# A decoder layer on eight cores: where the last attention group is transposed, where packed weights are loaded and decoded

## What was changed

- The second tile's transposes of the last two groups go into a bank of the scores; the output projection waits for each tile's copy by itself.
- The decoding of chunks 0 and 1 moves into step 7, that of chunk 2 behind the last copies of the tail.
- The packed gate and up weights are loaded in two halves, the first into the region of the context; the packed down weights are loaded as soon as the last transposes are done, their scales behind the attention.
- GpSimd takes the power for the last aggregates ahead of the first unit's low part, and the second unit's low part behind both gates; the low parts of the down weights are made a group at a time.

```diff
+    sim16 = sim[1][:].bitcast(F16)
+    def oT_bank(u, t):
+        return sim16 if t == 1 and u >= S - 2 else tr16
 def transpose_o(u, t, attend, bank_used):
-            if t == 1:
+            if t == 1 and u == S - 2:
+                pe.wait_ge(s_rel, 4 * S)
+            elif t == 1 and u == S - 1:
+                pe.wait_ge(s_oT, TT * u)
+            elif t == 1:
                 pe.wait_ge(s_oT, TT * u + 1)
...
-                    ins = nc.tensor.transpose(tr16[:, j * P:(j + 1) * P], o_n[:, t, part, h * DV:(h + 1) * DV],
-                                              ident16[:])
+                    ins = nc.tensor.transpose(oT_bank(u, t)[:, j * P:(j + 1) * P],
+                                              o_n[:, t, part, h * DV:(h + 1) * DV], ident16[:])
 def project_out(u, gap):
-            pe.wait_ge(s_oT, TT * u + 2)
...
             for t in range(TT):
+                pe.wait_ge(s_oT, TT * u + t + 1)
 def tail(gap):                                   # GpSimd
             scale_gate(u, 1)
+            aggregate_rsqrt(a, 0)
             gap(0)
-            aggregate_rsqrt(a, 0)
             aggregate_rsqrt(a, 1)
 def step(s, gap=no_gap):                         # VectorE
                 aggregate_scale(u, 1)
+            gap(0)
             sum_squares(s, 0)
 def last(gap):
             s, a, u = S - 1, S - 2, S - 3
+            gap(5)
             sum_squares(s, 1)
 def tail(gap):                                   # VectorE
             copy_oT(u, 0)
+            copy_oT(u, 1)
             aggregate_sums(a, 1)
-            copy_oT(u, 1)
             aggregate_norm(a, 0)
             gap(0)
             aggregate_norm(a, 1)
             aggregate_scale(a, 0)
-            gap(1)
             aggregate_scale(a, 1)
             gap(2)
...
-        self.gu_pk = mem.view("stage", [P, KT, words], I32)
+        self.gu_pk = [mem.view(region, [P, KT // 2, words], I32) for region in ("ctx", "stage")]
...
-    def load_gate_up(self, sp):
+    def load_gate_up(self, sp, n):
         for half in range(2):
-            sp.dma_start(self.gu_pk[half * P // 2:(half + 1) * P // 2], self.gate_up_packed.rearrange("g b c -> b g c")
-                         ).then_inc(self.s_gpk, 16)
+            sp.dma_start(self.gu_pk[n][half * P // 2:(half + 1) * P // 2],
+                         self.gate_up_packed[2 * n:2 * n + 2].rearrange("g b c -> b g c")).then_inc(self.s_gpk[n], 16)
...
+    def load_down_scales(self, sp):
         sp.dma_start(self.dn_scale, self.down_scales.rearrange("(a j) o -> a j o", a=1).broadcast_to([P, self.J, self.D])
                      ).then_inc(self.s_dsc, 16)
...
-            nc.gpsimd.tensor_tensor(self.w_dn[:, LO, a:b, :].rearrange("p j o -> p (j o)"),
-                                    self.dn_prod[:, t % 2, 0:size], value, ALU.subtract).then_inc(self.s_dlo, 1)
+            for j in range(a, b):
+                at = slice((j - a) * self.D, (j - a + 1) * self.D)
+                ins = nc.gpsimd.tensor_tensor(self.w_dn[:, LO, j, :], self.dn_prod[:, t % 2, at], value[:, at],
+                                              ALU.subtract)
+            ins.then_inc(self.s_dlo, 1)
...
+        def ctx_left():
+            sp.wait_ge(s_ctr, UNITS)
+            sp.wait_ge(s_clo, UNITS)
+            for pair in range(HU // 2):
+                sp.wait_ge(s_stkc[2][pair], STACKED)
...
-EARLY_VECTOR = {1: [0], 2: [1]}
+EARLY_VECTOR = {0: [(0, 0), (0, 1), (0, 2)], 5: [(1, 0)], 1: [(1, 1), (1, 2)]}
+TAIL_DECODE = {7: [(2, 0), (2, 1), (2, 2)]}
...
-TAIL_TENSOR = {12: (0, 2), 13: (2, 4), 15: (4, 6), 3: (6, 7), 4: (7, 8), 5: (8, 10), 21: (10, 12), 23: (12, 14), 25: (14, 16), 6: (16, 24)}
+TAIL_TENSOR = {13: (0, 2), 15: (2, 4), 3: (4, 6), 4: (6, 7), 5: (7, 10), 21: (10, 12), 23: (12, 14), 25: (14, 16), 6: (16, 24)}
 TAIL_GPSIMD = {1: (0, 17)}
-TAIL_VECTOR = {1: (0, 1), 2: (1, 3), 3: (3, 4), 4: (4, 6), 6: (6, 8), 7: (8, 16), 8: (16, 24)}
+TAIL_VECTOR = {2: (0, 2), 3: (2, 3), 4: (3, 6), 6: (6, 8), 7: (8, 16), 8: (16, 24)}
...
-                      lambda: (load_ctx(2), stack_ctx(1)), lambda: load_ctx(3), lambda: stack_ctx(2), lambda: stack_ctx(3)]
+                      lambda: (load_ctx(2), stack_ctx(1)), lambda: load_ctx(3), lambda: stack_ctx(2),
+                      lambda: (ctx_left(), fw.load_gate_up(sp, 0), stack_ctx(3))]
...
             sp.wait_ge(attention.s_wlo, attention.stages)
-            fw.load_gate_up(sp)
+            fw.load_gate_up(sp, 1)
             stack_x(0)
             stack_x(1)
             maxima_row(0, 0)
+            sp.wait_ge(attention.s_tro, TT * S)
+            fw.load_down(sp)
             maxima_row(0, 1)
             sp.wait_ge(attention.s_z, attention.z_all)
-            fw.load_down(sp)
+            fw.load_down_scales(sp)
             maxima_row(1, 0)
...
-            attend_last(lambda n: slots_at(TAIL_GPSIMD, step)(n) if n else (x_low(0), x_low(1)))
+            attend_last(lambda n: (x_low(n), slots_at(TAIL_GPSIMD, step)(n)))
...
-            attend_last(lambda n: decode_whole(dve, 2) if n == 0 else slots_at(TAIL_VECTOR, step)(n))
+            decode_gap, slots_gap = stages_at(dve, TAIL_DECODE), slots_at(TAIL_VECTOR, step)
+            attend_last(lambda n: (decode_gap(n), slots_gap(n)))
```

More of the change, by code:

```diff
@@ L787, in copy_oT @@
             nc.vector.tensor_copy(oT[:].rearrange("p a h t -> p (a h) t")[:, :, t * P:(t + 1) * P],
-                                  tr16.rearrange("p (j t) -> p j t", t=P)).then_inc(s_oT, 1)
+                                  oT_bank(u, t).rearrange("p (j t) -> p j t", t=P)).then_inc(s_oT, 1)
         def sum_squares(s, j):
@@ L1043, in attention_phase @@
     phase.S, phase.TT, phase.z_all = S, TT, TT * RESIDUALS[S]
-    phase.s_tqk, phase.s_silu, phase.s_ags, phase.s_oT = s_tqk, s_silu, s_ags, s_oT
+    phase.s_pp, phase.even_projected = s_pp, 6 * (1 + max(s for s in range(S) if ORDER[s][0] % 2 == 0))
+    phase.s_tqk, phase.s_silu, phase.s_ags, phase.s_oT, phase.s_tro = s_tqk, s_silu, s_ags, s_oT, s_tro
     phase.s_z, phase.s_x1, phase.s_wlo, phase.stages = s_z, s_x1, s_wlo, len(ALL_STAGES)
@@ L1078, in __init__ @@
         self.KT, self.J, self.I, self.D = KT, J, I, D
-        self.gu_pk = mem.view("stage", [P, KT, words], I32)
+        self.gu_pk = [mem.view(region, [P, KT // 2, words], I32) for region in ("ctx", "stage")]
         self.dn_pk = mem.view("out", [P, J, down_words], I32)
-        self.gu_words = mem.view("stage", [P, KT, I], U16)
+        self.gu_words = [mem.view(region, [P, KT // 2, I], U16) for region in ("ctx", "stage")]
         self.dn_words = mem.view("out", [P, J, D // 2], U16)
@@ L1102, in __init__ @@
         self.s_sld, self.s_str, self.s_scl = sem("scales_loaded"), sem("scales_transposed"), sem("scales_ready")
-        self.s_gpk, self.s_dpk = sem("gate_up_packed_loaded"), sem("down_packed_loaded")
+        self.s_gpk = [sem(f"gate_up_packed_loaded{n}") for n in range(2)]
+        self.s_dpk = sem("down_packed_loaded")
         self.s_dsc = sem("down_scales_loaded")
@@ L1157, in digits @@
             value = self.w_gu[:, b, a, :]
-            return value, [(b, self.gu_words[:, a, :], value)]
+            return value, [(b, self.gu_words[a // 2][:, a % 2, :], value)]
         value = self.w_dn[:, HI, a:b, :]
@@ L1170, in decode @@
                 eng.wait_ge(self.s_shift, 1)
-                eng.wait_ge(self.s_gpk, 32)
+                eng.wait_ge(self.s_gpk[0], 32)
+            if chunk == self.GU_CHUNKS // 2:
+                eng.wait_ge(self.s_gpk[1], 32)
             if t == 0:
@@ L1382, in maxima_row @@
                          m16[:, pair, :]).then_inc(s_mrow[pair], 16)
-        return load_gamma, load_ctx, stack_ctx, stack_x, maxima_row
+        return load_gamma, load_ctx, ctx_left, stack_ctx, stack_x, maxima_row
     def tensor(pe):
@@ L1496, in x_high @@
                 act.wait_ge(s_clo, UNITS)
+                act.wait_ge(fw.s_raw, fw.GU_CHUNKS // 2)
             nc.scalar.activation(x_parts[u][:, u % 2, HI, :], x_unit(u), ACT.Copy).then_inc(s_xhi, 1)
@@ L2167, in slots_at, with stages_at @@
             return gap
[L2169 to L2173, removed]
+        def stages_at(eng, plan):
             def gap(n):
-                for chunk in plan.get(n, ()):
-                    decode_whole(eng, chunk)
+                for chunk, stage in plan.get(n, ()):
+                    if chunk == stage == 0:
+                        eng.wait_ge(attention.s_pp, attention.even_projected)
+                    fw.decode(eng, chunk, stage)
             return gap
@@ L2187, in _ @@
         def _(sp):
-            load_gamma, load_ctx, stack_ctx, stack_x, maxima_row = cross.sync(sp)
+            load_gamma, load_ctx, ctx_left, stack_ctx, stack_x, maxima_row = cross.sync(sp)
             asides = [lambda: (load_ctx(0), load_ctx(1)), load_gamma, lambda: stack_ctx(0),
-                      lambda: (load_ctx(2), stack_ctx(1)), lambda: load_ctx(3), lambda: stack_ctx(2), lambda: stack_ctx(3)]
```

(9 more changed lines are left out.)

## The computation

```python
def attention(tokens, Wqg, Wkv, Wo, ls_iaw, ls_hws):        # 16 heads, DK 64, DV 128
    queries, gates = split(tokens @ Wqg)
    keys, values = split(tokens @ Wkv)
    queries, keys, values = l2norm(queries), l2norm(keys), l2norm(values)
    sim = einsum('bhid,bhjd->bhij', queries, keys)
    r = 1.0 / (exp(ls_iaw) + 1.0)
    aggr = einsum('bhij,bhjd->bhid', square(relu(1.0 - r * (1.0 - sim))), values)
    out = tanh_norm(aggr) * tanh(silu(gates)) * exp(ls_hws)
    return merge_heads(out) @ Wo

def cross(q, ctx, gamma):                                   # 8 heads of 32 rows, softmax over 512
    return gamma * (softmax(q_h @ ctx_h / sqrt(32)) @ ctx_h)

def ffn(x):                                                 # 4-bit weights, scales per group of 128
    gate, up = split(x @ dequant(gate_up_packed, gate_up_scales))   # 2 x 1408
    y = (silu(gate) * up) @ dequant(down_packed, down_scales)
    return y / sqrt(mean(y * y) + 1e-6)

x = layernorm(x + attention(x, ...))
x = layernorm(x + cross(x, ctx_2048, gamma))
x = layernorm(x + ffn(x))
```

## Where the time went without the edit

| what | before |
|---|---|
| time, median of 3 runs | 449.88 us (448.82 to 450.06) |
| profiled execution, its own time | 451.37 us |
| span of the profiled core (4) | 449.6 us |
| spans of cores 0, 1, 3, 5, 6 | 444.2, 444.2, 444.2, 444.2, 444.6 us, mean granted clock 0.991 to 0.995 |
| spans of cores 2, 4, 7 | 448.5, 449.6, 448.7 us, mean granted clock 0.987 to 0.988 |
| busy share of TensorE, VectorE, ScalarE, GpSimd | 89%, 80%, 62%, 52% |

### One profiled run, no edit

One profiled execution on the slowest core, in us unless ns is written; L12 is line 12 of the kernel. 1 busy time (PEld: TensorE's weight loads), 2 busy tenths in 40 slices (PEclk: granted clock), 3 DMA queues, 4 the chain that ended last, 5 costly groups with the idle time before them and its releaser, 6 DMA issues.

```text
span 449.6 us, 7210 instructions; the slowest of 8 cores (444.2 to 449.6 us)
## 1 busy us (share of the span) xinstructions
PE 401.1 (89%) x2388; PEld 216.5 (48%) x2388; DVE 361.7 (80%) x740; ACT 280.9 (62%) x609; POOL 232.5 (52%) x265
## 2 busy tenths in 40 slices
PE   1999999999899799999996789699988999999782
PEld 1354654545455355564564333143434547656440
DVE  1589799888988877776889978579999687878994
ACT  2585987584695573747354157367768797757651
POOL 9435353444443434444535045435756996657762
PEclk9999999999999999999999999699999999999998
DMA  8960432542506313105001007100000000000001
GB/s 201 305 164 1 99 103 58 153 117 72 148 17 165 82 47 75 34 0 126 5 0 49 23 0 172 59 24 12 2 0 1 1 0 1 3 0 1 24 26 47
DMA packets 15665, 27.18 MB, mean 60 GB/s; under 512 B 2824, under 2 KB 7304, under 8 KB 15500
## 3 DMA queue, kind: packets, MB, share of 16 engines
q1 hardware_dynamic: 15628, 26.72, 22.2%
HBM read 22.50 MB, written 1.05 MB: 52 GB/s over the span
## 4 chain that ended last, share of the span: by engine, by line
PE 46%; DVE 29%; ACT 10%; issue 6%; POOL 5%; DMA 3%; POOLq 0%; SPq 0%; ACTq 0%; DVEq 0%
PE bank L367 13%; PE bank L450 6%; PE bank L342 4%; PE bank L1447 4%; PE bank L415 3%; DVE r_w L770 3%; PE bank L1828 3%; PE bank L1403 2%; DVE c_mx L1626 2%; PE bank L1424 2%; DMA xs<-in_x 2%; POOL a_rno L717 2%; PE bank L1841 2%; DVE r_wo L770 2%; ACT r_wo L1883 2%
## 5 line engine op out<-in xcount | busy, mean ns | idle before, releaser
L367 PE MATMUL bank<-r_w,r_x_parts 128*128 128x512 f16 x504 | 115.9, 379 | 2.3 <-DVE r_w L770 2.3
L717 POOL TENSOR_TENSOR a_rno<-a_ssq,a_neg_half 128x8 f32<-128x8 f32 (+1 forms) x32 | 48.1, 1504 | 66.7 <-DVE a_ssq L796 66.4
L367 PEld LDWEIGHTS bank<-r_w,r_x_parts 128*128 128x128 f16 x504 | 47.4, 98 | 54.8 <-DVE r_w L770 3.3
L1596 POOL TENSOR_TENSOR r_v<-r_scores,r_v 128x512 f16<-128x512 f32 x32 | 39.2, 1230 | 50.3 <-ACT r_scores L1523 50.0
L1626 DVE TENSOR_REDUCE c_mx<-bank 128x1 f32<-128x512 f32 x64 | 43.0, 683 | 12.3 <-PE bank L1403 12.0
L1828 PE MATMUL bank<-r_ctx,r_w 128*128 128x256 f16 x352 | 45.7, 272 | 6.5 <-DVE r_wo L2012 4.9
L450 PE MATMUL bank<-r_wo,r_out_t 128*128 128x512 f16 x192 | 43.8, 379 | 1.5 <-DVE r_out_t L787 1.4
L1523 ACT ACTIVATE r_scores<-bank 128x512 f32<-128x512 f32 x64 | 37.9, 598 | 10.3 <-PE bank L1424 10.1
L1828 PEld LDWEIGHTS bank<-r_ctx,r_w 128*128 128x128 f16 x352 | 32.6, 98 | 23.4 <-issue 11.4
L770 DVE SCALAR_TENSOR_TENSOR r_w<-r_stage,r_w 128x256 f16<-128x256 f32 (+1 forms) x56 | 31.4, 616 | 8.8 <-ACT r_w L553 8.6
L724 POOL TENSOR_TENSOR a_ari<-a_ass,a_neg_half 128x4 f32<-128x4 f32 x16 | 19.4, 1215 | 29.6 <-DVE a_ass L823 29.6
(11 more groups left out here) (179 smaller groups left out, 865.1 us busy)
## 6 DMA issues: line engine op xcount, KB each, us to landing
r_stage<-in_w_qg SPq DMA_DIRECT2D x14, 384.0 KB, 4.9
r_stage<-in_w_kv SPq DMA_DIRECT2D x14, 384.0 KB, 5.3
r_stage<-in_w_o SPq DMA_DIRECT2D x16, 256.0 KB, 2.8
r_stacks<-r_ctx SPq DMA_DIRECT2D x48, 32.0 KB, 1.9
r_stage<-in_gate_up_packed SPq DMA_DIRECT2D x2, 704.0 KB, 8.7
r_wo<-in_down_scales SPq DMA_DIRECT2D x1, 1408.0 KB, 14.1
xs<-in_x SPq DMA_DIRECT2D x2, 512.0 KB, 11.5
r_ctx<-in_ctx SPq DMA_DIRECT2D x4, 256.0 KB, 5.8
```

The source lines that it names most:

```text
L367: ins = nc.tensor.matmul(pp[t][:], xT[a][:, kt, b * T + t * P:b * T + (t + 1) * P], w[k % 2][:, c, kt, kind * 512:(kind + 1) * 512], start ...
L717: nc.gpsimd.tensor_tensor(r, ssq[:, j, 0:heads], neg_half[:, 0:heads], ALU.pow).then_inc(s_pow, 1)
L1596: nc.gpsimd.tensor_tensor(w_lo[:, n % W_RING, :], wgt[:, h % 2, lt, :], w_hi[:, n % W_RING, :], ALU.subtract).then_inc(s_wlo, 1)
```

## On the chip

Faster: a run takes 0.53% less time than it did.

The changed kernel takes 447.1 us (median of 11 runs) where the kernel before, on the same chip, takes 449.33 us: a ratio of 0.9947, with a 95% interval of 0.9924 to 0.9969. It is faster by about half a per cent, and slower than the 442.5 us that were predicted. The spans of the profiled execution are 440.0 to 444.6 us (444.2 to 449.6 before).

The account below looks back on a forecast made before the run. It took TensorE in the attention tail as bound by a chain through VectorE, and the slowest core by a wait for maxima with a clock fall: -2.4 and -5 us, from 449.88 to 442.5, range 438.5 to 447.

Parts of the forecast that it names:

- The rearranged tail of attention: Attention tail: moving decoding off the chain through VectorE and giving the second tile its own bank saves 2.4 us.
- the three waits of TensorE: Attention tail: waits of 1.2 (gated output), 1.4 (shared bank) and 0.8 us (before a projection) go, less about 1 us.
- The late low half: First cross unit on GpSimd: its low half stands behind a power, delaying stacking and first scores; charged about 1 us.
- The slower case: Tail: late low half and queued maxima row open waits of 3 us or more, clock drops; 452 us, slower chance 0.06.
- The term of the row of maxima: Behind the tail, 281 to 292 us: earlier packed load ends a 3.4 us wait and clock fall; about 5 us, slowest core.
- later stages: Stages after the tail and the maxima row: claimed to run as before, so both gains stay; no term of their own.

## Afterwards

### Why the prediction missed: the tail's gain became a standstill

The kernel took 447.1 us where 442.5 was forecast, a hair above the range's top of 447; the direction was right, and the ratio of 0.9947 (0.9924 to 0.9969) is about a third of the gain that was counted.

**Main cause.** The rearranged tail of attention, counted as a gain of 2.4 us, was a loss. Two small parts of the change, the early load of the packed down weights and their low parts made a group at a time on GpSimd, applied to the kernel before without the rearranged tail, took it from 450.82 to 444.44 us (ratio 0.9862, 0.9837 to 0.9887). The whole change has these parts too and took 447.1 us. So what else is in it gave back 2.7 us by the medians, 3.8 by the ratios. In the traces most of it lies in the tail, from the last aggregation to the last projection: on average over the cores 25.9 us with the whole change against 24.9 with the two parts alone.

The rearrangement let TensorE into the next to last projection 2.7 us earlier. But it brought VectorE's first copy of the last transposed output forward by only 0.4 us on the slowest core, from 14.3 to 13.9 us behind the last aggregation, and by 0.8 on the one core at full clock. In between TensorE nearly stood still: from 248 to 252 us it was busy 0.7 to 2.3 us on the eight cores, where it had been busy 2.4 to 2.9. There or just behind, the granted clock fell to half on seven of the eight. The tail took 25.6 to 26.5 us on these and 24.6 on the eighth; before, it took 25.7 to 25.8 on four cores with an earlier clock fall and 24.1 on the four without. With that standstill filled by 14 matmuls whose result nobody reads, the clock held, the tail took 24.6 us on all cores, and the time went to 445.62 us (ratio 0.9883, 0.9856 to 0.9909). So by the medians the clock fall behind the standstill was worth 1.5 us of the 2.7.

The two levels and the release by activity are also what the Trainium skill states (TensorE: Matmul & The Clock Gate, the section "Part 1: The HAM clock gate"): 1.2 GHz when idle, 2.4 GHz when busy, and "the default state is throttled, and activity releases the throttle". The trace agrees: the granted clock read 0.50 behind the standstill and 1.00 when it was filled.

**The step that failed first: the three waits of TensorE, counted as 3.4 us, less 1.** The prediction took the sum of three of TensorE's waits in the tail (for the gated output, for the bank that both tiles' transposes shared, and ahead of a projection) as time that goes when they go. The waits did go, but for 0.4 us, and the tail at full clock became 0.5 us longer. They were slack against a later limit: TensorE's waits for VectorE's row maxima, which the sum left out, rose from 2.3 to 5.3 us in the tail. Behind the earlier projection, the last group still needs its squares summed, a power on GpSimd, a tanh on ScalarE and two gate products on GpSimd before VectorE can gate it, and the first row maxima stand ahead of that gating. The third chunk had been decoded inside this chain, where VectorE otherwise waits for other engines. Moved behind the last copies, its three passes of 1.6 us cost waits of 1.02 and 0.21 us. With this decoding alone put back, the first copy came 0.4 us later, yet the tail took 23.5 us on the one core whose clock held: 1.1 us less than in the whole change and 0.6 us less than before the change, where 2.4 were counted. The time stayed at 446.66 us, since seven cores still fell.

**The late low half was seen, and was not the main loss.** The prediction charged about 1 us for GpSimd making the first cross unit's low half behind a power. The first scores did wait 1.0 us. With that order put back the wait went, the tail at full clock took 24.0 us instead of 24.6, and the kernel took 446.03 us, which its interval does not separate from the whole change.

**The slower case that was named came true in part, and for another reason.** It had new waits of 3 us or more drop the clock in the tail, from the late low half and a late row of maxima. The clock did drop, but behind waits of 1.3 and 2.0 us for VectorE's maxima, and it still dropped on six cores with the late low half put back. The wait for the row of maxima, which this case had stay, went on all cores.

**The term of the row of maxima was right in mechanism, too large in size.** TensorE waited 3.0 to 3.4 us on three of eight profiled cores for a 2 KB row behind the down weights on the queue, with a clock fall behind the wait. Loading the packed weights early on the kernel before, with nothing else, ended the wait and brought the time from 449.84 to 446.44 us (ratio 0.9925, 0.9902 to 0.9948): 3.4 us, not 5. The 5 came from one profiled execution whose slowest core stood 5.4 us above the undisturbed ones; in 29 other runs of the kernel before, the slowest core stood 2.0 to 6.1 us above the middle of the eight in all but one, and mostly less than 4.

**The step that was missing: later stages do not run as before.** The prediction said they would and gave the split of the down weights' low parts no term. Alone it shortened the cross attention by about 2 us a core and the time from 449.84 to 448.07 us (ratio 0.9969, 0.9943 to 0.9995), less because a core with the long wait still ended last. VectorE's decoding pass beside the GpSimd operation went from 1.75 to 0.77 us, and TensorE's busy time in the 20 us behind 310 us from 18.0 to 20.0. This gain, which was not forecast, hid part of what the tail lost.

What stays open: the clock fall at 264 to 272 us, which cost about 1.5 us on two cores of the changed kernel and on four with the standstill filled, was not isolated. The order of TensorE's own work was not tested either: on the slowest core the first tile of the last group was ready for its transposes at 248.88 us, and they began at 252.32, behind a score block that had waited 1.99 us for a maximum. The halved load of the gate and up weights, which the whole change also has, was not run alone; up to the last aggregation the traces show no loss from it (238.5 us on average with the whole change, 238.6 with the two parts alone).

### What to carry to other kernels

A wait of the busiest engine is worth its length only if what ends the stretch comes forward too: follow the chain to the last consumer before adding waits up. Where it does not, an earlier start can gather small waits into one standstill, and here TensorE then paid again at half clock. Idle time of VectorE inside a chain of small operations is cheap room for other work (1.6 us of decoding there held up the next copy by 0.4 us), so look at what a move takes the work out of. Time the parts of a change one by one, since here two of them beat the whole.

### What the runs showed of the hardware that was not expected

Three decoding passes of VectorE that met a GpSimd operation ended just behind it, whether it took 2.25 or 1.15 us. In the kernel before (core 0) the pass that began at 311.57 ended at 313.32, 0.28 us behind the GpSimd operation's end at 313.04; others ended at 304.93 and 323.42, 0.28 and 0.29 us behind ends at 304.65 and 323.13. With the operation of 1024 elements cut in two halves, which ran from 310.45 to 313.02, the pass began at 311.24 and ended at 312.01, before the second half was done. The Trainium skill (Trainium Architecture — The Big Picture, "What this means for kernel authors") calls the port pair that the two engines share "an exclusive lock (not a bandwidth split)", and the trace agrees: 1.75 us beside the long operation, 0.77 beside the short ones.

The other surprise was that adding work helped: 14 useless matmuls in a standstill took 1.5 us off, 447.1 to 445.62 us by the medians.
